# A gated block of eight layers on eight cores: conv taps times a diagonal of the row statistic, router logits in one product

## The chip, the cores and the metric

The kernel runs on one Trainium2 chip. Each of its 8 cores works on one batch element of the same program, with its own inputs and no traffic between cores. A core has TensorE (PE, matrix products into PSUM), VectorE (DVE), ScalarE (ACT), GpSimd (POOL) and SyncE (SP, here the DMA queue). The metric is the device time of the slowest core in microseconds (us), for one launch.

## The reference, cut to what matters

Inputs per batch element are x (128 tokens by 128 features) and a context of 77 rows by 128. Four residual steps follow each other:

```
x = x + tanh(g_xattn[0]) * cross_attention_0(context, query = layernorm(x))
x = x + tanh(g_ffn[0])   * ffn_0(layernorm(x))
x = x + tanh(g_xattn[1]) * cross_attention_1(layernorm(x), context)
x = x + tanh(g_ffn[1])   * ffn_1(layernorm(x))

def ffn_0(u):                                  # 8 experts, 2 taken for each token
    c = causal_depthwise_conv(u, 3 taps) + dw_bias
    c = silu(pw_w @ c + pw_b)
    y = u + c
    logits = y @ router_w.T + router_b
    rw = softmax of the two largest logits, spread over the 8 experts
    ye = silu(y @ expert_w[e].T + expert_b[e]) for each expert e
    h = rmsnorm(y + (sum_e rw[e] * ye[e]) @ out_w.T + out_b) * norm_w
    return h + gelu(h @ ff_down.T + b) @ ff_up.T + b
```

ffn_1 is a larger mixture: 64 experts in 8 groups, 8 taken for each token, squared ReLU, and a shared expert. The change touches ffn_0 up to its routing, and the products in front of it.

## The kernel before, in words

Every engine has its own instruction list, written out by hand, in the order of the code; semaphores tie the lists together. There is no planner: what stands in a list in front of a waiting instruction is done first, what stands behind it waits too. All inputs are loaded by DMAs at the start, on SyncE's queue.

The program's stages, each named by the tiles that end them:

- **Statistics and scores.** `head` (x, x transposed, context transposed) lands; TensorE multiplies the context with x transposed (`scores`), ScalarE centres x into `xc`.
- **G.** `att_n` is the normalised attention, `gated_merge` the gated merge matrix. `G = att_n.T @ gated_merge` (L613) is copied to SBUF by VectorE (L482). Then `x1 = xc + ctx.T @ G` is built in one PSUM bank (`x1_ps`) and its transpose in another (`x1T_ps`, residual by an identity product, L624).
- **Row statistic.** ScalarE squares and sums x1 (L378), GpSimd raises the sum to -1/2 (L306, `rstd`). Since x1 is centred, `rstd * x1` is the layernorm.
- **Taps.** Three products `x1_T.T @ (pw_T * dwk[k])` (one for each conv tap, `tap2`, `tap1`, `tap0`) run before the statistic is known. Each comes out with tokens on partitions, is multiplied by `rstd` for each partition while it leaves PSUM (ScalarE for taps 2 and 0, L388; VectorE for tap 1, L491), and is turned by TensorE into `pw_ps` with a shift of 0, 1 or 2 columns. `keep_warm` issues products of ones that nobody reads; one stands in front of the turn of tap 2 and one in front of that of tap 1.
- **y.** ScalarE takes silu of `pw_ps` (`s_T`, L391), VectorE makes `u_T = x1_T * rstd` (rstd as a row, turned by TensorE, L494) and `y_T = s_T + u_T` (L506).
- **Logits.** `logits0_ps` is filled by three products: the router bias as a product of a row of ones and `r0b` (1 row, early, between the x1 residual and G's use), `u_T` by the router matrix (after the taps), `s_T` by the router matrix (after silu).
- **Experts.** Four one-row products put the expert bias into four banks (`eb`), then `y_T` is multiplied with four pairs of experts (`ez_ps`, eight passes, L613). ScalarE takes silu of each bank (L396), VectorE multiplies it by the routing weight (`es_w`, L523), TensorE turns and sums the eight (`comb`, L624).
- **Routing.** VectorE takes the 8 sorted logits (`max`, L510) and a copy (`lv`, L511) from PSUM, `mid` is minus half the sum of the best two; ScalarE takes tanh (`th`), VectorE makes `rw` (L518).

A product on fp32 data is two passes in the trace (two MATMUL records, with two LDWEIGHTS); a turn, a product with `is_transpose`, is one.

## Time and profile before

| | |
|---|---|
| runs | 42.36, 43.06, 44.20 us (median 43.06) |
| the profiled execution | 42.31 us |
| its span on the slowest core (core 1) | 40.5 us; all cores 39.9 to 40.5 us |
| span of core 0 | 40.1 us |
| granted TensorE clock in the records | 1.000 on cores 0 to 5, 0.997 and 0.998 on 6 and 7 |
| busy share of the span | TensorE 91%, VectorE 58%, ScalarE 58%, GpSimd 23% |
| chain that ended last | TensorE 85%, VectorE 3%, ScalarE 2%, GpSimd 1% |
| DMA | 6.07 MB; all of it moved in the first 23 us, but for the output |

The difference of 1.8 us between 42.31 and 40.5 lies around the span. TensorE's share is high because the code fills its waits with products nobody reads, and because passes overlap in the records; so it is read from the timeline what each stage waits for, and not from the share. A line of the timeline is a run of like instructions: start, time from the first's start to the last's end, engine, line, operation, tiles, shape, count, and in brackets idle time of the engine ahead of it with its releaser.

### The profile page before, as it was taken

What the parts mean: (1) busy time and instruction counts of PE and PEld (TensorE: products, weight loads), DVE (VectorE), ACT (ScalarE), POOL (GpSimd) and SP (SyncE); (2) the same over time, 40 slices, a digit from 0 to 9 for tenths busy, and PEclk for the clock granted to TensorE, in tenths of its full rate; (3) what the DMA queues carried; (4) which work ended last, traced back from release to release, by engine and by line L of the source; (5) the groups of instructions that cost most, each with busy time, mean ns of one, the idle gap of its engine ahead of it and who ended that gap; (6) DMA issues with size and microseconds to landing.
All of it is one profiled execution on the core that took longest, in us unless ns stands there. A gap on an engine that the chain in (4) does not pass through costs nothing.

```text
span 40.5 us, 826 instructions; the slowest of 8 cores (39.9 to 40.5 us)
## 1 busy us (share of the span) xinstructions
PE 36.8 (91%) x273; PEld 31.8 (78%) x273; DVE 23.4 (58%) x92; ACT 23.3 (58%) x55; POOL 9.3 (23%) x33
## 2 busy tenths in 40 slices
PE   2999999989999999999979999999999999999500
PEld 2657868868788789975827999999999999999300
DVE  2306693924957961672683458889999996000300
ACT  2904869366409995348995389999699760000000
POOL 3604704039400000803100470009450000000000
PEclk9999999999999999999999999999999999999999
DMA  0297794999898999999989710000000000000001
GB/s 0 31 281 55 94 219 124 314 277 306 254 294 262 340 297 339 395 362 291 352 275 378 310 60 0 0 0 0 0 16 0 0 0 0 0 0 0 0 23 42
DMA packets 1640, 6.07 MB, mean 150 GB/s; under 512 B 191, under 2 KB 868, under 8 KB 1508
## 3 DMA queue, kind: packets, MB, share of 16 engines
q1 hardware_dynamic: 1636, 6.02, 51.1%
q8 instruction: 2, 0.03, 0.4%
q14 instruction: 2, 0.02, 0.3%
HBM read 5.95 MB, written 0.07 MB: 149 GB/s over the span
## 4 chain that ended last, share of the span: by engine, by line
PE 85%; DVE 3%; ACT 2%; issue 2%; POOL 1%; DVEq 0%
PE bank L613 29%; PE bank L768 19%; PE bank L775 18%; PE bank L635 13%; PE bank L624 6%; POOL rstd L306 1%; ACT att L415 1%; ACT squares L378 1%; DVE x2c_total L559 1%; DVE x_out L606 1%; DVE neg_scores L551 1%; PE bank L619 1%; DVE neg_top L552 1%; DVEq L267 0%; DVEq L605 0%
## 5 line engine op out<-in xcount | busy, mean ns | idle before, releaser
L768 PE MATMUL bank<-x3c_T,up_sb 128*128 128x128 f32 x68 | 8.3, 276 | 0.0
L635 PE MATMUL bank<-const-bfloat16-1.0 128*128 128x256 bf16 x37 | 7.4, 355 | 0.8 <-PEq L851 0.8
L768 PEld LDWEIGHTS bank<-x3c_T,up_sb 128*128 128x128 f32 x68 | 7.9, 192 | 0.0
L775 PE MATMUL bank<-down_sb,hid 128*128 128x128 f32 x64 | 7.5, 275 | 0.0
L775 PEld LDWEIGHTS bank<-down_sb,hid 128*128 128x128 f32 x64 | 7.3, 192 | 0.0
L359 ACT ACT_TABLE_LOAD x5 | 6.4, 1283 | 0.8 <-PEq L851 0.7
L598 DVE TENSOR_TENSOR hid<-sq,c_T 128x512 f32<-128x512 f32 x8 | 6.2, 834 | 0.0
L635 PEld LDWEIGHTS bank<-const-bfloat16-1.0 128*128 128x128 bf16 x37 | 4.6, 132 | 2.0 <-issue 0.7
L426 ACT ACTIVATE relu<-bank 128x512 f32<-128x512 f32 (+1 forms) x9 | 5.0, 562 | 0.6 <-PE bank L768 0.6
L306 POOL TENSOR_TENSOR rstd<-ssq,neg_half 128x1 f32<-128x1 f32 x4 | 2.3, 565 | 12.7 <-ACT squares L378 12.7
L429 ACT ACTIVATE sq<-relu 128x512 f32<-128x512 f32 (+1 forms) x7 | 4.2, 600 | 0.2
L352 POOL TENSOR_TENSOR sq<-relu 128x512 f32<-128x512 f32 x2 | 2.1, 1040 | 3.5 <-ACT relu L426 3.5
L606 DVE SCALAR_TENSOR_TENSOR x_out<-bank,esum,x3s 128x128 f32<-128x128 f32 x1 | 0.4, 351 | 4.1 <-PE bank L775 4.1
L378 ACT ACTIVATE squares<-bank 128x129 f32<-128x129 f32 x4 | 1.1, 279 | 2.0 <-PE bank L613 2.0
L613 PE MATMUL bank<-expT,y_T 128*128 128x256 f32 x8 | 2.0, 389 | 0.0
L613 PEld LDWEIGHTS bank<-expT,y_T 128*128 128x128 f32 x8 | 1.4, 190 | 0.2
L523 DVE TENSOR_TENSOR es_w<-es,rw 128x256 f32<-128x256 f32 x4 | 1.5, 422 | 0.1
L396 ACT ACTIVATE es<-bank 128x256 f32<-128x256 f32 x4 | 1.4, 377 | 0.1
L624 PE MATMUL bank<-ident,es_w 128*128 128x128 f32 x8 | 1.3, 283 | 0.0
L455 DVE BATCH_NORM_STATS2 bn<-head 128x6 f32<-128x128 f32 x1 | 0.3, 294 | 1.7 <-DMA head<-head_in 1.7
L624 PEld LDWEIGHTS bank<-ident,es_w 128*128 128x128 f32 x8 | 0.9, 141 | 0.5 <-issue 0.3
L388 ACT ACTIVATE conv_taps<-bank,rstd 128x128 f32<-128x128 f32 x2 | 0.7, 368 | 0.6 <-POOL rstd L306 0.6
(193 smaller groups left out, 58.5 us busy)
## 6 DMA issues: line engine op xcount, KB each, us to landing
down_sb<-down_w SPq DMA_DIRECT2D x1, 2176.0 KB, 18.3
up_sb<-up_w SPq DMA_DIRECT2D x2, 768.0 KB, 11.6
up_sb<-up_w SPq DMA_DIRECT2D x1, 640.0 KB, 8.5
expT<-expert_T SPq DMA_DIRECT2D x1, 512.0 KB, 5.4
xattn<-xattn_in SPq DMA_DIRECT2D x1, 321.0 KB, 6.4
ffn<-ffn_in SPq DMA_DIRECT2D x1, 225.0 KB, 4.3
head<-head_in SPq DMA_DIRECT2D x1, 178.5 KB, 2.5
xattn<-xattn_in SPq DMA_DIRECT2D x1, 128.0 KB, 3.3
```

What stands on the lines that cost most here:

```text
L306: signal(g.tensor_tensor(rstd[:, n:n + 1], var, neg_half[:], ALU.pow), rstd_name)
L352: g.tensor_tensor(sq[:, cols], relu[:, cols], relu[:, cols], ALU.mult).then_inc(squared_pool, 1)
L359: a.preload_act_table(function)
L378: signal(a.activation(squares[:, n, :], src, ACT.Square, scale=scale, accum_out=ssq[:, n:n + 1]), name)
L426: a.activation(relu[:, cols], z_bank[n % Z_BANKS][:, 0:cols.stop - cols.start], ACT.Relu).then_inc(relu_done, 1)
L429: a.activation(sq[:, cols], relu[:, cols], ACT.Square).then_inc(squared_act, 1)
L598: v.tensor_tensor(hid[:, (n - 1) * GW:n * GW].rearrange("p (j t) -> p j t", t=P), sq[:, group_slice(n)].rearrange("p (j t) -> p j t", t=P) ...
L613: last = mm(dst, a_, b_, start=start, stop=stop)
L624: return mm(dst, src, ident[0:rows, 0:rows], start=start, stop=stop, is_transpose=True)
L635: mm(bank[spare][:, 0:2 * P], bf16_ones[:, 0:P], bf16_ones, start=True, stop=True)
L768: last = mm(dst, up_sb[:, at:at + P], x3c_T[:], start=True, stop=True)
L775: last = mm(routed_ps, hid[:, at:at + P], down_sb[:, SH + at:SH + at + P], start=n == 1 and j == 0, stop=n == GROUPS and j == JB - 1)
```

## The change

1. The turn of the x residual (`xc` into `x1T_ps`) moves in front of G, and the second `keep_warm` there issues 9 instead of 10.
2. The one-row product for the router bias goes; VectorE adds `r0b` while it reads the logits (an add, then `max` on its result, instead of `max` and a copy that both read PSUM).
3. Taps 2 and 1 are copied by ScalarE unscaled, before the statistic; VectorE makes `rstd_diag = ident * rstd`, and two full products with the diagonal take the place of two turns. Tap 0 is still scaled on ScalarE and turned. The two single `keep_warm` between the taps go. Two of the tap banks are others.
4. The product of `u_T` with the router matrix goes, and the one of `s_T` becomes one of `y_T`.
5. The two small `g_ffu` operations on VectorE move from in front of `y_T` to behind the copy of `comb_T`.

```diff
--- before.py
+++ after.py
@@ -156,6 +156,7 @@
 
         x1_T = sb("x1_T", [P, P])
         conv_taps = sb("conv_taps", [P, KD, D])
+        rstd_diag = sb("rstd_diag", [P, P])
         u_T = sb("u_T", [P, P])
         s_T = sb("s_T", [P, P])
         y_T = sb("y_T", [P, P])
@@ -211,7 +212,7 @@
         ksum_ps, scores_ps = bank[2][:, 0:LK], bank[3][:, 0:LK]
         ez_ps = [bank[n][:, 0:CW] for n in range(CHUNKS)]
         G_ps, rstd_row_ps, pw_ps, comb_ps = bank[4][0:LK, 0:DX], bank[5][:, 2 * P:3 * P], bank[4][:, 0:P], bank[4][:, 0:P]
-        taps_ps = bank[2][:, P:2 * P], bank[6][:, P:2 * P], bank[4][:, P:2 * P]
+        taps_ps = bank[0][:, P:2 * P], bank[6][:, P:2 * P], bank[2][:, P:2 * P]
         x1_ps, x1T_ps = bank[5][:, 0:DX], bank[6][:, 0:P]
         x2_ps, x2T_ps = x1_ps, x1T_ps
         logits0_ps, bias_ps, out_ffd_ps = bank[7][:, 0:E0], bank[3][:, 3 * P:3 * P + 1], bank[2][:, 0:HID + 1]
@@ -243,7 +244,7 @@
         once = {name: sem(name) for name in (
             "first_const ones_ready gl_ones_ready ident_ready consts_ready eps_ready mask_ready gates_ready merge_scaled merge_gated merge_b_ready "
             "G_pad rms_eps_ready b_row_ready b_mean_ready ones_row_ready neg_mean_ready x_centred xc_mean_ready pwk_ready ffd_ready g_norm_ready ffu_mean g_ffu_ready "
-            "tap0_done tap1_done tap2_done tap_by_act tap_by_dve ksum_done scores_done scores_read ln0_stats ln0_mean ln0_var ln0_rstd shifted_ready att_exp att_ready KT_done V_done KT_copied V_mean "
+            "tap0_done tap1_done tap2_done tap_copied tap0_scaled diag_ready ksum_done scores_done scores_read ln0_stats ln0_mean ln0_var ln0_rstd shifted_ready att_exp att_ready KT_done V_done KT_copied V_mean "
             "V_centred G_done G_copied x1_done WK_done WK_copied bqK_copied bias_ready conv_bias_ready "
             "ln1_ssq ln1_rstd x1T_done x1T_copied rstd_row_done uT_ready pw_done silu_ready y_ready yb_ready logits0_done "
             "mid_ready tanh_ready rw_ready ez_done es_ready weighted comb_done "
@@ -382,10 +383,12 @@
             act.wait_ge(conv_loaded, 16)
             wait(act, "bias_ready")
             signal(a.activation(conv_bias[:], bias_ps, ACT.Identity, bias=pwb), "conv_bias_ready")
+            for k in (2, 1):
+                wait(act, f"tap{k}_done")
+                a.activation(conv_taps[:, k, :], taps_ps[k], ACT.Copy).then_inc(once["tap_copied"], 1)
             wait(act, "ln1_rstd")
-            for k in (2, 0):
-                wait(act, f"tap{k}_done")
-                a.activation(conv_taps[:, k, :], taps_ps[k], ACT.Copy, scale=rstd[:, 1:2]).then_inc(once["tap_by_act"], 1)
+            wait(act, "tap0_done")
+            signal(a.activation(conv_taps[:, 0, :], taps_ps[0], ACT.Copy, scale=rstd[:, 1:2]), "tap0_scaled")
             wait(act, "pw_done")
             wait(act, "conv_bias_ready")
             signal(a.activation(s_T[:], pw_ps, ACT.Silu, bias=conv_bias[:]), "silu_ready")
@@ -486,9 +489,9 @@
                 v.tensor_scalar(pwk[:, k, :], pw_T, dwk[:, k:k + 1], None, ALU.mult).then_inc(once["pwk_ready"], 1)
             wait(dve, "x1T_done")
             signal(v.tensor_copy(x1_T[:], x1T_ps), "x1T_copied")
+            wait(dve, "ident_ready")
             wait(dve, "ln1_rstd")
-            wait(dve, "tap1_done")
-            signal(v.tensor_scalar(conv_taps[:, 1, :], taps_ps[1], rstd[:, 1:2], None, ALU.mult), "tap_by_dve")
+            signal(v.tensor_scalar(rstd_diag[:], ident[:], rstd[:, 1:2], None, ALU.mult), "diag_ready")
             wait(dve, "rstd_row_done")
             wait(dve, "x1T_copied")
             signal(v.tensor_tensor(u_T[:], x1_T[:], rstd_row_ps, ALU.mult), "uT_ready")
@@ -496,10 +499,6 @@
             dve.wait_ge(ffu_loaded, 16)
             link(v.bn_stats(ffu_bn[:], ffu[:]))
             signal(v.bn_aggr(ffu_mv[:], ffu_bn[:]), "ffu_mean")
-            wait(dve, "ffu_mean")
-            wait(dve, "gates_ready")
-            v.tensor_scalar(g_ffu[:, 0:D], ffu[:], ffu_mv[:, 0:1], tg[0:HID + 1, 2:3], ALU.subtract, ALU.mult).then_inc(once["g_ffu_ready"], 1)
-            v.tensor_scalar(g_ffu[:, MEAN_AT:], ffu_mv[:, 0:1], tg[0:HID + 1, 2:3], None, ALU.mult).then_inc(once["g_ffu_ready"], 1)
 
             wait(dve, "silu_ready")
             wait(dve, "uT_ready")
@@ -507,9 +506,8 @@
 
             wait(dve, "logits0_done")
             dve.wait_ge(once["consts_ready"], 4)
-            mark(v.max(top0[:, 0:8], logits0_ps))
-            mark(v.tensor_copy(lv[:, 0:E0], logits0_ps))
-            own()
+            link(v.tensor_tensor(lv[:, 0:E0], logits0_ps, r0b, ALU.add))
+            link(v.max(top0[:, 0:8], lv[:, 0:E0]))
             signal(v.tensor_scalar(mid[:], top0[:, 0:1], top0[:, 1:2], -0.5, ALU.add, ALU.mult), "mid_ready")
             link(v.match_replace(mr0[:], top0[:].rearrange("p (a b) -> p a b", b=8)[:, :, 0:2], lv[:], PICKED))
             mark(v.tensor_scalar(half[:], mr0[:, 0:E0], IS_PICKED, 0.5, ALU.is_ge, ALU.mult))
@@ -525,6 +523,10 @@
             signal(v.tensor_scalar(yb_T[:], y_T[:], out_b, None, ALU.add), "yb_ready")
             wait(dve, "comb_done")
             signal(v.tensor_copy(comb_T[:], comb_ps), "comb_copied")
+            wait(dve, "ffu_mean")
+            wait(dve, "gates_ready")
+            v.tensor_scalar(g_ffu[:, 0:D], ffu[:], ffu_mv[:, 0:1], tg[0:HID + 1, 2:3], ALU.subtract, ALU.mult).then_inc(once["g_ffu_ready"], 1)
+            v.tensor_scalar(g_ffu[:, MEAN_AT:], ffu_mv[:, 0:1], tg[0:HID + 1, 2:3], None, ALU.mult).then_inc(once["g_ffu_ready"], 1)
 
             wait(dve, "ffd_done")
             signal(v.tensor_copy(hp_mean[:], ffd_ps[:, HID:]), "hp_mean_ready")
@@ -623,10 +625,6 @@
                 rows = src.shape[0]
                 return mm(dst, src, ident[0:rows, 0:rows], start=start, stop=stop, is_transpose=True)
 
-            def tap(k, **group):
-                late = KD - 1 - k
-                return turned(pw_ps[:, late:], conv_taps[0:P - late, k, :], **group)
-
             bf16_ones = nc.const_aps.tensor(1.0, (P, 2 * P), BF16)
 
             def keep_warm(spare, n):
@@ -645,20 +643,17 @@
             pe.wait_ge(head_loaded, 16)
             product(ksum_ps, ones_pp[:], ctx_T, "ksum_done")
             product(scores_ps, x_T, ctx_T, "scores_done")
-            keep_warm(5, 10)
+            keep_warm(5, 9)
+            wait(pe, "ident_ready")
+            wait(pe, "x_centred")
+            turned(x1T_ps, xc[:, 0:D], stop=False)
             pe.wait_ge(once["eps_ready"], 5)
             wait(pe, "merge_gated")
             wait(pe, "att_ready")
             product(G_ps, att_n[:], gated_merge[:], "G_done")
 
-            wait(pe, "ident_ready")
-            wait(pe, "x_centred")
             wait(pe, "xc_mean_ready")
             product(x1_ps, ident[:], xc[:], stop=False)
-            turned(x1T_ps, xc[:, 0:D], stop=False)
-            pe.wait_ge(conv_loaded, 16)
-            wait(pe, "rms_eps_ready")
-            product(logits0_ps, ones_pp[0:1, :], r0b[0:1, :], stop=False)
             pe.wait_ge(xattn0_loaded, 16)
             wait(pe, "b_row_ready")
             wait(pe, "b_mean_ready")
@@ -666,6 +661,8 @@
             wait(pe, "G_copied")
             product(x1_ps, ctx_in, G[:], "x1_done", start=False)
             product(x1T_ps, G[:, 0:D], ctx_in, "x1T_done", start=False)
+            pe.wait_ge(conv_loaded, 16)
+            wait(pe, "scores_read")
             product(bias_ps, pw_T, dwb, "bias_ready")
             keep_warm(4, 2)
 
@@ -675,27 +672,23 @@
                 product(taps_ps[k], x1_T[:], pwk[:, k, :]).then_inc(once[f"tap{k}_done"], 1)
             wait(pe, "ln1_rstd")
             signal(turned(rstd_row_ps, rstd[:, 1:2].broadcast_to([P, P])), "rstd_row_done")
-            keep_warm(1, 1)
-            pe.wait_ge(once["tap_by_act"], 1)
-            tap(2, stop=False)
-            keep_warm(1, 1)
-            wait(pe, "tap_by_dve")
-            tap(1, start=False, stop=False)
-            pe.wait_ge(once["tap_by_act"], 2)
-            signal(tap(0, start=False), "pw_done")
-
-            wait(pe, "uT_ready")
-            product(logits0_ps, u_T[:], r0_T, start=False, stop=False)
-            wait(pe, "scores_read")
+            pe.wait_ge(once["tap_copied"], 1)
+            wait(pe, "diag_ready")
+            product(pw_ps, conv_taps[:, 2, :], rstd_diag[:], stop=False)
+            pe.wait_ge(once["tap_copied"], 2)
+            product(pw_ps[:, 1:], conv_taps[0:P - 1, 1, :], rstd_diag[0:P - 1, 0:P - 1], start=False, stop=False)
+            wait(pe, "tap0_scaled")
+            signal(turned(pw_ps[:, 2:], conv_taps[0:P - 2, 0, :], start=False), "pw_done")
+
             wait(pe, "conv_bias_ready")
             pe.wait_ge(eb_loaded, 16)
             for n in range(CHUNKS):
                 expert_bias(n)
 
-            wait(pe, "silu_ready")
-            product(logits0_ps, s_T[:], r0_T, "logits0_done", start=False)
+            wait(pe, "rms_eps_ready")
+            wait(pe, "y_ready")
+            product(logits0_ps, y_T[:], r0_T, "logits0_done")
             pe.wait_ge(exp_loaded, 16)
-            wait(pe, "y_ready")
             for n in range(CHUNKS):
                 product(ez_ps[n], y_T[:], expT[:, n * CW:(n + 1) * CW], start=False).then_inc(once["ez_done"], 1)
             wait(pe, "mid_ready")
```

TensorE's list around G, before (names: `xc` the centred x, `conv,ones_pp` the one-row bias product, `G,xattn` the use of G):

```order
L635 MATMUL bank<-const-bfloat16-1.0 128x256 x10
L613 MATMUL bank<-gated_merge,att_n 77x130 [waits att_ready,merge_gated,eps_ready]
L613 MATMUL bank<-xc,ident 128x130 [waits xc_mean_ready,x_centred,ident_ready]
L624 MATMUL bank<-ident,xc 128x128
L613 MATMUL bank<-conv,ones_pp 128x8 [waits rms_eps_ready,conv_loaded]
L613 MATMUL bank<-G,xattn 128x130 [waits ones_row_ready,b_mean_ready,G_copied,b_row_ready,xattn0_loaded]
```

and now:

```order
L633 MATMUL bank<-const-bfloat16-1.0 128x256 x9
L626 MATMUL bank<-ident,xc 128x128 [waits x_centred,ident_ready]
L615 MATMUL bank<-gated_merge,att_n 77x130 [waits att_ready,merge_gated,eps_ready]
L615 MATMUL bank<-xc,ident 128x130 [waits xc_mean_ready]
L615 MATMUL bank<-G,xattn 128x130 [waits ones_row_ready,b_mean_ready,G_copied,b_row_ready,xattn0_loaded]
```

The turn stands where the tenth warm-up stood, and between the residual product and the use of G nothing is left.

TensorE's list from the statistic to the experts, before (`tap_by_act`, `tap_by_dve`: a scaled tap is in SBUF):

```order
L624 MATMUL bank<-ident,rstd 128x128 [waits ln1_rstd]
L635 MATMUL bank<-const-bfloat16-1.0 128x256
L624 MATMUL bank<-ident,conv_taps 128x128 [waits tap_by_act]
L635 MATMUL bank<-const-bfloat16-1.0 128x256
L624 MATMUL bank<-ident,conv_taps 128x127 [waits tap_by_dve]
L624 MATMUL bank<-ident,conv_taps 128x126 [waits tap_by_act]
L613 MATMUL bank<-conv,u_T 128x8 [waits uT_ready]
L613 MATMUL bank<-eb,ones_pp 128x256 [waits eb_loaded,conv_bias_ready,scores_read]
L613 MATMUL bank<-eb,ones_pp 128x256 x3
L613 MATMUL bank<-conv,s_T 128x8 [waits silu_ready]
L613 MATMUL bank<-expT,y_T 128x256 [waits y_ready,exp_loaded]
```

and now:

```order
L626 MATMUL bank<-ident,rstd 128x128 [waits ln1_rstd]
L615 MATMUL bank<-rstd_diag,conv_taps 128x128 [waits diag_ready,tap_copied]
L615 MATMUL bank<-rstd_diag,conv_taps 128x127 [waits tap_copied]
L626 MATMUL bank<-ident,conv_taps 128x126 [waits tap0_scaled]
L615 MATMUL bank<-eb,ones_pp 128x256 [waits eb_loaded,conv_bias_ready]
L615 MATMUL bank<-eb,ones_pp 128x256 x3
L615 MATMUL bank<-conv,y_T 128x8 [waits y_ready,rms_eps_ready]
L615 MATMUL bank<-expT,y_T 128x256 [waits exp_loaded]
```

Two turns are two full products that wait for the diagonal, and the logits wait for `y_T`, where they waited for silu.

VectorE's list from `y_T` to the routing weights, the piece of the difference:

```order
-L506 TENSOR_TENSOR y_T<-s_T,u_T 128x128
-L510 MAX top<-bank 128x8
-L511 COPY lv<-bank 128x8
-L513 TENSOR_SCALAR mid<-top 128x1
+L505 TENSOR_TENSOR y_T<-s_T,u_T 128x128
+L509 TENSOR_TENSOR lv<-bank,conv 128x8
+L510 MAX top<-lv 128x8
+L511 TENSOR_SCALAR mid<-top 128x1
```

`max` now reads what the instruction ahead of it wrote, and waits for it.

## Rows read from the trace of the kernel before

**Rows 1.** From the page: the chain that ended last, by line.

```profile
PE bank L613 29%; PE bank L768 19%; PE bank L775 18%; PE bank L635 13%; PE bank L624 6%; POOL rstd L306 1%; ACT att L415 1%; ACT squares L378 1%; DVE x2c_total L559 1%; DVE x_out L606 1%; DVE neg_scores L551 1%; PE bank L619 1%; DVE neg_top L552 1%; DVEq L267 0%; DVEq L605 0%
```

**Rows 2.** Timeline, core 1, around G: start, duration, engine, operation, tiles, count, idle before.

```profile
4.27 2.34 PE L635 MATMUL bank<-const-bfloat16-1.0 128*128 128x256 bf16 x10
6.41 0.64 PE L613 MATMUL bank<-gated_merge,att_n 128*77 128x130 f32 x2
...
7.36 0.38 PE L613 MATMUL bank<-conv,ones_pp 1*128 1x8 f32 x2
7.67 0.49 PE L613 MATMUL bank<-G,xattn 97*128 97x130 f32 x2
...
5.91 0.26 DVE L475 TENSOR_SCALAR att_n<-att,inv_total 128x77 f32<-128x77 f32 x1
...
7.08 0.29 DVE L482 COPY G<-bank 77x130 f32<-77x130 f32 x1 [0.58 <-PE bank L613]
...
8.42 0.29 DVE L488 COPY x_T<-bank 128x128 f32<-128x128 f32 x1 [0.34 <-PE bank L613]
```

**Rows 3.** Timeline, core 0, the same place.

```profile
7.28 0.49 PE L613 MATMUL bank<-G,xattn 97*128 97x130 f32 x2
...
6.74 0.29 DVE L482 COPY G<-bank 77x130 f32<-77x130 f32 x1 [0.27 <-PE bank L613]
```

**Rows 4.** Timeline, core 1, the taps; the first row is a window that splits the group.

```profile
8.86 0.35 PE L613 MATMUL bank<-pwk,x_T 128*128 128x128 f32 x1
...
8.86 0.91 PE L613 MATMUL bank<-pwk,x_T 128*128 128x128 f32 x6
...
10.11 0.44 PE L624 MATMUL bank<-ident,conv_taps 127*128 127x127 f32 x2
...
8.78 0.58 POOL L306 TENSOR_TENSOR rstd<-ssq,neg_half 128x1 f32<-128x1 f32 x1 [2.04 <-ACT squares L378]
...
8.20 0.28 ACT L378 ACTIVATE squares<-bank 128x129 f32<-128x129 f32 x1 [0.72 <-PE bank L613]
...
9.42 0.75 ACT L388 ACTIVATE conv_taps<-bank,rstd 128x128 f32<-128x128 f32 x2 [0.56 <-POOL rstd L306]
```

**Rows 5.** Timeline, core 1, from the gated tap sum to the expert products.

```profile
10.61 0.71 PE L613 MATMUL bank<-eb,ones_pp 1*128 1x256 f32 x8
11.25 0.39 PE L613 MATMUL bank<-conv,s_T 128*128 128x8 f32 x2
11.49 1.97 PE L613 MATMUL bank<-expT,y_T 128*128 128x256 f32 x8
...
10.59 0.37 ACT L391 ACTIVATE s_T<-bank,conv_bias 128x128 f32<-128x128 f32 x1 [0.42 <-PE bank L624]
...
10.90 0.20 DVE L502 TENSOR_SCALAR g_ffu<-ffu_mv,tg 33x1 f32<-33x1 f32 x1
11.03 0.27 DVE L506 TENSOR_TENSOR y_T<-s_T,u_T 128x128 f32<-128x128 f32 x1
```

**Rows 6.** Timeline, core 1, routing; narrow windows split the groups of four.

```profile
11.68 0.17 DVE L510 MAX8 top<-bank 128x8 f32<-128x8 f32 x1 [0.38 <-PE bank L613]
11.77 0.15 DVE L511 COPY lv<-bank 128x8 f32<-128x8 f32 x1
11.95 0.21 DVE L513 TENSOR_SCALAR mid<-top 128x1 f32<-128x1 f32 x1
...
12.87 0.76 DVE L523 TENSOR_TENSOR es_w<-es,rw 128x256 f32<-128x256 f32 x2
...
13.92 0.42 DVE L523 TENSOR_TENSOR es_w<-es,rw 128x256 f32<-128x256 f32 x1
...
13.51 0.38 ACT L396 ACTIVATE es<-bank 128x256 f32<-128x256 f32 x1
```

**Rows 7.** Timeline, core 1, VectorE behind the experts.

```profile
15.91 0.16 DVE L530 COPY hp_mean<-bank 128x1 f32<-128x1 f32 x1 [0.75 <-PE bank L613]
```

**Rows 8.** Timeline, core 1, ten warm-ups later on.

```profile
19.24 1.28 PE L635 MATMUL bank<-const-bfloat16-1.0 128*128 128x256 bf16 x10
```

## The prediction

> **What bounds the kernel now.** The first view is the page's chain of waits by line [rows 1]: of the 40.5 us span 85% is TensorE, most of it L613, the helper of all small products. That says little by itself, since products nobody reads fill the waits. So the second view is the timeline of the first 15 us, engine by engine, read for one question at each hand-over: what did the late instruction really wait for. Five hand-overs lie where the change works. The rest of the program is untouched and hangs on `comb_T` in one chain, so I take a shift at the expert sum as a shift of the end.
>
> First, G. On core 1 `att_n` is ready at 5.91 + 0.26 = 6.17 us, but ten warm-ups from 4.27 take 2.34 us and G starts at 6.41 [rows 2]. Its copy ends at 7.08 + 0.29 = 7.37, and the product that uses it starts only at 7.67, 0.30 later; on core 0 the copy ends at 6.74 + 0.29 = 7.03 and the product starts at 7.28, 0.25 later [rows 3]. Between them stands the one-row bias product at 7.36 [rows 2]. The same kind of hand-over without it, VectorE's copy of `x1_T` to the first tap, takes 8.86 - (8.42 + 0.29) = 0.15 [rows 2, 4].
>
> Second, the taps. Six passes end at 8.86 + 0.91 = 9.77; the first takes 0.35, so the other five end 0.11 apart: tap 2 at 9.33, tap 1 at 9.55, tap 0 at 9.77. The statistic is there at 8.78 + 0.58 = 9.36, and ScalarE's two scaled taps fill 9.42 to 10.17. The last turn ends at 10.11 + 0.44 = 10.55 [rows 4]. So the last tap is late because its products are, not because of the statistic.
>
> Third, y and logits. `s_T` ends at 10.59 + 0.37 = 10.96, and `y_T` is made from 11.03 to 11.30. The `s_T` product could start at 11.0 but starts at 11.25, when the eight one-row expert-bias passes from 10.61 are through; the expert products follow at 11.49 [rows 5].
>
> Fourth, the eight expert passes end at 11.49 + 1.97 = 13.46 [rows 5]; the last silu runs from 13.51 to 13.89, the last `es_w` from 13.92 [rows 6]. Fifth, the routing weights open `es_w` at 12.87. Two `es_w` take 0.76 and one 0.42, so they stand 0.34 apart at best; the fourth could start at 12.87 + 3 x 0.34 = 13.89. The two chains are within 0.03 of each other [rows 6]: whichever gets later sets the end.
>
> **The change part by part** (core 1, the slowest; plus is slower).
>
> (a) *Turn in front of G, a warm-up less.* The turn is one pass in place of one pass; warm-ups are 0.21 to 0.23 apart there (2.34 for ten) [rows 2], so G still starts at about 6.41. What it leaves behind G is not waited for, since `G_copied` is. 0.00; bounds: -0.09, if the turn is shorter than a warm-up and G follows `att_n` by 0.15, and +0.1, if `xc` were late.
>
> (b) *Bias product gone.* The use of G follows its copy by 0.15 instead of 0.30: -0.15 on core 1, and 0.25 - 0.15 = -0.10 on core 0 [rows 2 to 4]. Bounds: 0, if the five semaphores that the product waits for, not the one-row product, make the 0.30, and -0.25 at the other end. I take -0.15, as the row of the tap is the same hand-over. Everything up to the statistic moves with it, the squares that start at 8.20 [rows 4] too.
>
> (c) *Taps.* ScalarE now makes three evictions behind tap 2. The nearest unscaled one from PSUM is the square at 0.28, a scaled one takes 0.37 [rows 4]. Tap 2: 9.37 to 9.65, tap 1: 9.65 to 9.93, tap 0 scaled: 9.93 to 10.30 if they don't overlap at all, 9.80 to 10.17 if they do as much as `tap 0`'s own arrival allows. TensorE's side: the diagonal starts about 9.42, as ScalarE did behind the statistic, and takes some 0.29 like the copy of `x1_T` [rows 2, 4]: 9.71. First pass 0.15 later, 9.86, ends after 0.35 at 10.21; three more at 0.11 give 10.54, the turn of tap 0 one more, 10.65, against 10.55. The two removed warm-ups were not in the way. +0.10. Bounds: 0 (ScalarE's route with full overlap), and +0.33 (three evictions of 0.37 in a row from 9.36 end at 10.47, the turn 0.38 behind it at 10.85, less 10.55 = 0.30, and 0.03 for a hand-over).
>
> (d) *g_ffu out of the way.* `y_T` starts 0.07 behind `s_T`, and a 0.20 us `g_ffu` from 10.90 is still running [rows 5]; the last `es_w` starts 0.03 behind its silu [rows 6]. So -0.02, bounds -0.04 and 0. In its new place it fits into VectorE's 0.75 us idle ahead of 15.91 [rows 7]; without that cover it would cost the 0.20 and its larger sibling, some 0.5.
>
> (e) *Logits wait for y.* `y_T` would end at 11.30 + 0.10 - 0.02 = 11.38. The product then starts 0.15 later at most (as above), 0.05 at least, say 0.12: 11.50, against 11.25. Here is the cost that the taps did not have before: silu had 0.25 of slack behind the expert biases, and `y_T` has none. So (c) to (e) together are +0.25 at the logits and, since the expert products stand behind them in the list, +0.25 there. The expert biases end by 11.25 whatever happens, as the `u_T` product ahead of them is gone. Bounds of the three together: +0.05 and +0.55.
>
> (f) *VectorE's add.* Now `mid` starts at 11.95, 0.31 behind the end of the logits (11.25 + 0.39 = 11.64). `max` and the copy overlap (11.68, 11.77), `mid` follows the copy's end by 0.03. After: 0.04, an add of 0.15 (as the copy), 0.04, `max` 0.17, 0.04, together 0.44 [rows 6]: +0.13. The first `es_w` has 0.03 of slack, so +0.10 on the path. Bounds: 0 and +0.15.
>
> Sum at the expert sum on core 1: 0 - 0.15 + 0.25 + 0.10 = **+0.20 us**; on core 0 it is +0.25. The removed `u_T` product, `scores_read` at another place and the other banks cost nothing: nobody waits there, and each tap bank's last reader is long done.
>
> **The rivals.**
>
> *A small loss (forecast).* +0.20 on 42.31 is 42.5 for an execution like the profiled one.
>
> *A small gain.* The bias product cost 0.25, the hand-over to the logits is 0.05, ScalarE's evictions overlap and the diagonal is no limit. Then -0.25 + 0.05 + 0.05 = -0.15: 42.2. For it: two small products and three warm-ups fewer on the busiest engine. Against: none of them but the bias product stood in front of something late.
>
> *ScalarE's queue.* The order is tap 2, tap 1, tap 0, all behind the products; without overlap (c) is +0.33 and the sum +0.43: 42.7. For it: the two scaled ones stand 0.37 apart, no overlap at all. Against: the second one waited for its product at 9.77.
>
> *Slower, beyond 2%: TensorE's clock falls.* Ten warm-ups take 2.34 us at 4.27 and 1.28 us at 19.24 [rows 2, 8]: the lower level (1.2 GHz) and the upper (2.4 GHz) by their spacing, although the records name a granted clock of 1.00 for both. The change takes out three warm-ups and makes TensorE idle for some 0.4 us before `y_T`. If the level fell there, the eight expert passes (1.97) would take twice as long, and what follows them a while too: at least +1.7, 44.2. It decides from the point where the engine's idle time between 9.7 and 11.5 makes the chip lower the clock. Against: 0.4 us is little beside the busy stretches on both sides, and no row here shows a fall behind such a pause. The Trainium skill (TensorE: Matmul & The Clock Gate, Part 4: PE-mode transpose) says that transposes don't count as TensorE's activity for the clock as products do. By that rule four product passes in place of two turns make up for warm-ups lost, and I lower this rival's chance a little.
>
> *The change doesn't do what it says.* Only the turn in front of G is of that kind: with `att_n` ready at 6.17, G can't start before it [rows 2]. It is in (a), at 0.
>
> **How the numbers follow.** Chances: small loss 50%, small gain 22%, ScalarE's queue 16%, clock 5%, and 7% for something that none of them names, half on each side. The first three cases are all within 2% (0.86 us, about what a measurement of this kernel can tell from no change). So faster by over 2%: 0.04; slower by over 2%: 0.07; within: 0.89. For the time: the profiled execution took 42.31, the median shown is 43.06, and the four executions shown (42.31, 42.36, 43.06, 44.20) have a median of 42.7. I put the sum on that: 42.7 + 0.2 = **42.9 us**. The range runs from the small gain on an execution like the profiled one, 42.2, to ScalarE's queue on one like the median, 43.06 + 0.43 = 43.5; the clock case is outside.
>
> **What would show it.** (b) right: the use of G starts 0.15 behind its copy. (c): the last turn ends about 1.8 us behind the start of the first tap, before 10.55 - 8.86 = 1.69. (e): logits start after `y_T` ends and TensorE idles ahead of them; the expert products are 0.1 later on core 1. (f): `mid` starts 0.43 to 0.44 behind the logits, and the last `es_w` more than 0.1 behind its silu, where it was 0.03. Wrong would be: `es_w` still tied to the silus, or expert passes 0.4 apart.

## The result, and the profile after

The changed kernel takes 42.47 us (median of 22 runs, 42.34 to 44.52), the kernel before, run beside it, 42.35 us (median of 22, 41.99 to 45.0). The ratio is 1.0044 with a 95% interval of 1.0026 to 1.0062: no change by the 2% bound, but the whole interval lies above 1, so the change loses 0.0044 x 42.35 = 0.19 us (0.11 to 0.26). The forecast was +0.20 on the sum, within 2%, and 42.9 us as the time. The sum held. The time did not, and nor did what it says: 42.9 lies below the 43.06 shown as the median before, so read against that number it names a small gain, where the kernel lost.

First the cores (span, granted clock), since one of them stands apart.

```profile
core: us from the first to the last instruction, mean granted TensorE clock
core 0: 40.3 us, clock 1.000
core 1: 40.3 us, clock 0.995
...
core 3: 41.2 us, clock 1.000
...
core 7: 40.6 us, clock 1.000
```

Core 3 is 0.9 us longer than core 0. TensorE's timeline of both says why (start, duration, engine, operation, tiles, count, idle before); core 0 first:

```profile
3.33 0.68 PE L615 MATMUL bank<-head,ones_pp 128*128 128x77 f32 x2
...
6.27 0.42 PE L615 MATMUL bank<-gated_merge,att_n 128*77 128x130 f32 x2 [0.52 <-DVE att_n L478]
...
7.16 0.46 PE L615 MATMUL bank<-G,xattn 97*128 97x130 f32 x2 [0.25 <-DVE G L485]
...
8.32 0.91 PE L615 MATMUL bank<-pwk,x_T 128*128 128x128 f32 x6
9.06 0.27 PE L626 MATMUL bank<-ident,rstd 128*128 128x128 f32 x1
9.35 0.68 PE L615 MATMUL bank<-rstd_diag,conv_taps 128*128 128x128 f32 x4
9.87 0.27 PE L626 MATMUL bank<-ident,conv_taps 126*128 126x126 f32 x1
10.07 0.71 PE L615 MATMUL bank<-eb,ones_pp 1*128 1x256 f32 x8
11.02 0.36 PE L615 MATMUL bank<-conv,y_T 128*128 128x8 f32 x2 [0.23 <-DVE y_T L505]
11.23 1.97 PE L615 MATMUL bank<-expT,y_T 128*128 128x256 f32 x8
```

and core 3:

```profile
3.61 0.68 PE L615 MATMUL bank<-head,ones_pp 128*128 128x77 f32 x2 [0.34 <-DMA head<-head_in]
...
6.65 0.64 PE L615 MATMUL bank<-gated_merge,att_n 128*77 128x130 f32 x2
...
7.76 0.76 PE L615 MATMUL bank<-G,xattn 97*128 97x130 f32 x2
```

The head landed 0.28 later there, and the same two products take 0.64 and 0.76 instead of 0.42 and 0.46: core 3 ran them at the lower clock level, like core 1 of the kernel before [rows 2], whose G took 0.64 too. Which core this meets changes from profile to profile: G takes 0.64 on cores 1 and 4 before, and 0.64 and 0.62 on cores 3 and 7 after. A comparison of two slowest cores would have mixed that in. So the readings below are medians over the undisturbed cores of each profile (mean granted clock 0.99 or more, G at the upper level), each timed from the start of its own first G pass. So measured, the end of `x_out` is at 31.832 before (6 cores, 31.829 to 31.840) and at 32.070 after (5 cores, 32.060 to 32.077): +0.238. On the chips of e1 to e8 most executions had cores at a lower granted clock, with e4 and e5 all of them, so for e3 to e8 no timed ratio is given, and e1 to e8 are read by undisturbed cores alone.

VectorE and ScalarE of core 0 after, in the stretch of the change:

```profile
5.86 0.26 DVE L478 TENSOR_SCALAR att_n<-att,inv_total 128x77 f32<-128x77 f32 x1
...
6.72 0.29 DVE L485 COPY G<-bank 77x130 f32<-77x130 f32 x1 [0.27 <-PE bank L615]
...
8.92 0.29 DVE L494 TENSOR_SCALAR rstd_diag<-ident,rstd 128x128 f32<-128x128 f32 x1 [0.74 <-POOL rstd L307]
...
10.58 0.29 DVE L505 TENSOR_TENSOR y_T<-s_T,u_T 128x128 f32<-128x128 f32 x1 [0.51 <-ACT s_T L394]
11.41 0.17 DVE L509 TENSOR_TENSOR lv<-bank,conv 128x8 f32<-128x8 f32 x1 [0.54 <-PE bank L615]
11.61 0.17 DVE L510 MAX8 top<-lv 128x8 f32<-128x8 f32 x1
11.82 0.21 DVE L511 TENSOR_SCALAR mid<-top 128x1 f32<-128x1 f32 x1
...
12.74 1.43 DVE L521 TENSOR_TENSOR es_w<-es,rw 128x256 f32<-128x256 f32 x4
```

```profile
8.81 0.50 ACT L388 ACTIVATE conv_taps<-bank 128x128 f32<-128x128 f32 x2 [0.49 <-PE bank L615]
9.32 0.37 ACT L391 ACTIVATE conv_taps<-bank,rstd 128x128 f32<-128x128 f32 x1
10.18 0.37 ACT L394 ACTIVATE s_T<-bank,conv_bias 128x128 f32<-128x128 f32 x1 [0.49 <-PE bank L626]
...
12.28 1.35 ACT L399 ACTIVATE es<-bank 128x256 f32<-128x256 f32 x4
```

The reader is to see four hand-overs. The use of G starts at 7.16, 0.15 behind its copy (6.72 + 0.29), where it was 0.25 [rows 3]. The last turn ends at 10.14, 1.82 behind the first tap, where it was 1.69 [rows 4]. TensorE idles before the product on `y_T`, and the expert passes queue behind it. And the last `es_w`, which starts 0.42 before 14.17, at 13.75, now stands 0.12 behind the last silu (12.28 + 1.35 = 13.63), where it was 0.03 [rows 6]: routing alone sets the end.

The events of all kernels, in us behind G's first pass (e1 to e8 and e10 are the experiments):

| | before | after | e1 | e2 | e3 | e4 | e5 | e6 | e7 | e8 | e10 |
|---|---|---|---|---|---|---|---|---|---|---|---|
| cores | 6 | 5 | 5 | 6 | 4 | 6 | 2 | 4 | 5 | 3 | 6 |
| use of G starts | 0.994 | 0.892 | 0.891 | 0.891 | 0.993 | 0.994 | 0.890 | 0.892 | 0.891 | 0.891 | 0.891 |
| first tap starts | 2.181 | 2.050 | 2.050 | 2.050 | 2.180 | 2.180 | 2.050 | 2.049 | 2.048 | 2.049 | 2.048 |
| last turn ends | 3.871 | 3.872 | 3.741 | 3.741 | 4.003 | 3.873 | 3.872 | 3.872 | 3.871 | 3.871 | 3.741 |
| `y_T` ends | 4.620 | 4.601 | 4.492 | 4.490 | 4.735 | 4.620 | 4.601 | 4.601 | 4.600 | 4.602 | 4.490 |
| expert passes start | 4.814 | 4.962 | 4.715 | 4.685 | 4.947 | 4.919 | 4.901 | 4.963 | 4.814 | 4.963 | 4.684 |
| `mid` starts | 5.271 | 5.551 | 5.169 | 5.141 | 5.403 | 5.374 | 5.487 | 5.420 | 5.402 | 5.550 | 5.140 |
| `x_out` ends | 31.832 | 32.070 | 31.727 | 31.703 | 31.962 | 31.935 | 32.000 | 31.982 | 31.916 | 32.069 | 31.701 |

Within one kernel the last row spreads by 0.002 to 0.029, by 0.047 in e7.

### The profile page after: what moved, and what is told of

It reads as the page before. It is cut to its first block, busy times and chain, and to the rows that moved or that the text cites. A ratio compares the mean times of both kernels' runs of the same rounds, so it can differ in the third digit from the quotient of the medians.

```text
span 41.2 us, 818 instructions; the slowest of 8 cores (40.0 to 41.2 us)
## 1 busy us (share of the span) xinstructions
PE 36.9 (89%) x268; PEld 31.7 (77%) x268; DVE 23.5 (57%) x92; ACT 23.3 (56%) x56; POOL 9.3 (23%) x33
## 4 chain that ended last, share of the span: by engine, by line
PE 76%; DMA 7%; DVE 4%; ACT 3%; issue 3%; POOL 1%; DVEq 0%
PE bank L615 29%; PE bank L761 19%; PE bank L768 17%; DMA head<-head_in 7%; PE bank L626 5%; PE bank L633 5%; POOL rstd L307 1%; ACT att L418 1%; ACT squares L379 1%; ACT s_T L394 1%; DVE x2c_total L561 1%; DVE x_out L608 1%; DVE neg_scores L553 1%; DVE y_T L505 1%; PE bank L621 1%
## 5 line engine op out<-in xcount | busy, mean ns | idle before, releaser
L633 PE MATMUL bank<-const-bfloat16-1.0 128*128 128x256 bf16 x34 | 6.7, 358 | 0.8 <-PEq L844 0.8
L615 PE MATMUL bank<-G,xattn 97*128 97x130 f32 x4 | 1.2, 380 | 0.0
```

The lines of the kernel that those rows point to most:

```text
L615: last = mm(dst, a_, b_, start=start, stop=stop)
L633: mm(bank[spare][:, 0:2 * P], bf16_ones[:, 0:P], bf16_ones, start=True, stop=True)
```

## The experiments

Theory A is the prediction's: the parts add up as in its sum, with the taps' cost partly hidden until the logits hang on `y_T`. Theory B: each part has its own price, whatever the others do. Four kernels (e1 to e4) take the parts one at a time into the kernel before. Three (e6 to e8) undo one of them in the changed kernel, and e5 moves a wait there. Two (e9, e10) follow what these found. Part (a) has no kernel of its own.

### e1: the one-row bias product left out

```
-            product(logits0_ps, ones_pp[0:1, :], r0b[0:1, :], stop=False)
...
-            product(logits0_ps, u_T[:], r0_T, start=False, stop=False)
+            product(logits0_ps, u_T[:], r0_T, stop=False)
```

Its two waits move behind the products where they are still needed; the router bias is missing from the logits.

> The kernel before without the one-row product for the router bias, and nothing in its place (the bias is left out of the logits). Theory (the one-row product delays the use of G): the product on G starts 0.15 us behind the end of G's copy in place of 0.25 to 0.30, the taps 0.13 earlier against G, the program 0.13 us shorter, a ratio of 0.997. Rival (the five semaphores of the product on G make the gap): the gap stays 0.25, the ratio is 1.000.

Measured: use of G -0.103, first tap -0.131, end -0.105; timed, a ratio of 1.0075 (0.9989 to 1.016), which settles nothing. Core 3, VectorE and TensorE:

```profile
6.68 0.29 DVE L482 COPY G<-bank 77x130 f32<-77x130 f32 x1 [0.27 <-PE bank L613]
```

```profile
7.11 0.46 PE L613 MATMUL bank<-G,xattn 97*128 97x130 f32 x2
```

The use stands 0.14 behind the copy. Its passes take 0.46 instead of 0.49 [rows 3], which is the 0.03 more at the first tap. The expert passes gain only 0.10, 0.03 less than in e2, and the trace says where: this kernel has the `rms_eps` wait at the product on `u_T`. With it `uT_ready` gets a semaphore instruction of its own, the weight load of that product starts at 3.504 behind G's first pass (core 3) where e2 has 3.445 (core 4), and the expert biases start at 3.826 where e2 has 3.796. So the 0.03 is a matter of this kernel's waits, and e2 is the cleaner price of the part.

### e2 and e10: the same two passes, from all 128 rows

```
-            product(logits0_ps, ones_pp[0:1, :], r0b[0:1, :], stop=False)
+            product(logits0_ps, ident[:], r0b, stop=False)
```

The sum is the same (identity times the bias in every row), with the same waits, the same place and as many passes.

> The kernel before with the router bias as a full 128-row product (identity times the bias, which lies broadcast on all partitions), at the same place: two passes, as the one-row product has. Theory (the switch between one-row and full products costs, not the passes): as without the product, the use of G 0.15 us behind the copy, 0.13 us shorter, 0.997. Rival (the passes and their weight loads in front of G's use cost): the gap stays 0.25 and the ratio is 1.000.

> The kernel of e2 once more, on the chip of e9, since its timed ratio (0.993 to 1.001) did not tell it from 1.000: 0.13 us shorter than the kernel before, 0.997, on undisturbed cores the end 31.70 us behind G.

Measured: end -0.129, on e10's chip -0.131. Timed, e2 gave 0.997 (0.9929 to 1.001), e10 0.9954 (0.9926 to 0.9982), which is -0.19 us (-0.31 to -0.08). Core 4 of e2, VectorE, then TensorE:

```profile
6.78 0.29 DVE L482 COPY G<-bank 77x130 f32<-77x130 f32 x1 [0.27 <-PE bank L613]
```

```profile
6.91 0.29 PE L613 MATMUL bank<-conv,ident 128*128 128x8 f32 x2
7.21 0.46 PE L613 MATMUL bank<-G,xattn 97*128 97x130 f32 x2
```

The product is still there, and takes 0.29; the one-row form took 0.38 [rows 2]. The use follows the copy by 0.14. So the price was neither the product nor its waits but the one-row form between full ones. TensorE's weight loads show the stall: those of the turn and of the bias product, core 1 of the kernel before, then core 4 of e2:

```profile
7.05 0.14 PEld L624 LDWEIGHTS bank<-ident,xc 128*128 128x128 f32 x1
7.36 0.29 PEld L613 LDWEIGHTS bank<-conv,ones_pp 1*128 1x128 f32 x2 [0.17 <-issue]
```

```profile
6.69 0.14 PEld L624 LDWEIGHTS bank<-ident,xc 128*128 128x128 f32 x1
6.80 0.30 PEld L613 LDWEIGHTS bank<-conv,ident 128*128 128x128 f32 x2
```

The one-row weights start 0.31 behind the turn's (on the undisturbed core 0 too, 6.96 against 6.65), with TensorE's weight loading idle for 0.17, and the full ones 0.11 behind. The Trainium skill (TensorEngine Tiling (Array Packing), Key Properties) says that changing the tiling mode drains TensorE. The trace agrees with such a stall, 0.13 us at the end of the program for one such product; that the one-row form is another tiling mode is argued from the fit, as no record names the mode. For a learner this is the find of the case: all that part (b) of the change gained could be had by one line, at no cost elsewhere.

### e3: the taps' part alone

```
+            for k in (2, 1):
+                wait(act, f"tap{k}_done")
+                a.activation(conv_taps[:, k, :], taps_ps[k], ACT.Copy).then_inc(once["tap_copied"], 1)
...
-            tap(2, stop=False)
+            product(pw_ps, conv_taps[:, 2, :], rstd_diag[:], stop=False)
```

with the diagonal, the tap banks and the three small warm-ups as in the change; the logits, the router bias and `g_ffu` stay as before.

> The kernel before with part 3 of the change alone (taps 2 and 1 copied early, diagonal, two full products, no warm-ups between). Theory A, as the prediction had it: the last turn ends 0.10 to 0.13 us later, but silu has 0.25 us of slack in front of the logits, so the expert products don't move: ratio 1.000. Theory B: the expert-bias passes stand behind the last turn in TensorE's list and move with it, so the whole program is 0.13 us longer: 1.003.

Measured: last turn +0.132, expert passes +0.133, end +0.130. Core 4, TensorE:

```profile
10.14 0.27 PE L627 MATMUL bank<-ident,conv_taps 126*128 126x126 f32 x1
...
10.47 0.71 PE L616 MATMUL bank<-eb,ones_pp 1*128 1x256 f32 x8
11.12 0.39 PE L616 MATMUL bank<-conv,s_T 128*128 128x8 f32 x2
```

Theory A's slack is not there. The expert-bias passes stand behind the last turn in TensorE's list, so a later turn pushes them, and with them the `s_T` product. Silu is ready 0.29 ahead of that product in both kernels (`s_T` ends at 4.276 and the product starts at 4.570 before, 4.410 and 4.703 here), but silu is not what the product waits for. Theory B holds.

### e4: the logits as one product on y, alone

```
-            product(logits0_ps, u_T[:], r0_T, start=False, stop=False)
...
-            product(logits0_ps, s_T[:], r0_T, "logits0_done", start=False)
+            product(logits0_ps, y_T[:], r0_T, "logits0_done", start=False)
```

> The kernel before with the product of u_T with the router matrix gone and that of s_T replaced by one of y_T (bias product kept). Theory: logits wait for y_T, the first expert pass starts 0.15 us later against G, and so does all behind it: 0.15 us longer, 1.0035. Rival (TensorE has two passes fewer and the expert biases end earlier, which pays the wait back): no change in the first expert pass, 1.000.

Measured: expert passes +0.105, end +0.103. Core 2, VectorE, then TensorE:

```profile
10.62 0.27 DVE L506 TENSOR_TENSOR y_T<-s_T,u_T 128x128 f32<-128x128 f32 x1
```

```profile
10.95 0.39 PE L613 MATMUL bank<-conv,y_T 128*128 128x8 f32 x2 [0.16 <-DVE y_T L506]
11.20 1.97 PE L613 MATMUL bank<-expT,y_T 128*128 128x256 f32 x8
```

The product starts 0.06 behind `y_T`. In the changed kernel it is 0.15 (11.02 against 10.87): something else is added there.

### e5: one wait instead of two on that product

In the changed kernel, the wait for the `rms_eps` memset (long done) moves from before the product on `y_T` to before the expert biases:

```
+            wait(pe, "rms_eps_ready")
...
-            wait(pe, "rms_eps_ready")
             wait(pe, "y_ready")
             product(logits0_ps, y_T[:], r0_T, "logits0_done")
```

> The changed kernel with one semaphore wait moved: the logits product on y_T waits for y_T alone, and the long-satisfied wait for the VectorE constant stands in front of the expert biases. Theory (in the changed kernel two waits on one product are split over a semaphore instruction of its own, 0.05 us, and the weight load; in e4 with one wait the load started 0.05 us behind y_T, in the changed kernel 0.115): the first expert pass and the end are 0.06 us earlier than in the changed kernel. Rival (a satisfied wait is free; the difference is the slower y_T addition, 0.29 against 0.27): no change.

Measured against after: expert passes -0.061, `mid` -0.064, end -0.070 (2 cores, 31.999 and 32.001). Core 0:

```profile
10.58 0.29 DVE L505 TENSOR_TENSOR y_T<-s_T,u_T 128x128 f32<-128x128 f32 x1 [0.52 <-ACT s_T L394]
```

```profile
10.93 0.39 PE L615 MATMUL bank<-conv,y_T 128*128 128x8 f32 x2
```

With two waits the trace has the late one as a semaphore instruction of its own, 0.051 us, and the product's weight load starts 0.115 behind `y_T`; with one it starts 0.052 behind. So a wait that holds nothing up costs 0.06 on the critical path, by its place in the list.

### e6: the router bias back in PSUM

The changed kernel, with the bias as a full product (e2's form) behind the `x1` residual, and `max` and the copy reading PSUM as before:

```
-            link(v.tensor_tensor(lv[:, 0:E0], logits0_ps, r0b, ALU.add))
-            link(v.max(top0[:, 0:8], lv[:, 0:E0]))
+            mark(v.max(top0[:, 0:8], logits0_ps))
+            mark(v.tensor_copy(lv[:, 0:E0], logits0_ps))
+            own()
```

> The changed kernel with the router bias put into the bank by a full 128-row product (identity times the bias) behind the x1 residual, and VectorE's max and copy straight from PSUM as before, so no add. Theory (the add and its wait cost 0.13 us in front of mid, of which 0.10 reach the path): mid starts 0.13 earlier behind the logits, the last es_w again 0.03 behind its silu, the program 0.10 us shorter than the changed one. Rival (the expert passes alone set the end): no change.

Measured against after: `mid` -0.131, end -0.088. Core 0, VectorE:

```profile
11.37 0.17 DVE L509 MAX8 top<-bank 128x8 f32<-128x8 f32 x1 [0.54 <-PE bank L616]
...
11.64 0.21 DVE L512 TENSOR_SCALAR mid<-top 128x1 f32<-128x1 f32 x1
```

`mid` stands 0.27 behind the start of `max` here and 0.41 behind the start of the add in the changed kernel (11.82 - 11.41). The end takes 0.088 of the 0.131: from there on the silus hold `es_w` back.

### e7: two logits products again

The changed kernel, with the `u_T` product in front of the expert biases and the `s_T` product behind them; VectorE's add stays.

```
+            product(logits0_ps, u_T[:], r0_T, stop=False)
...
-            product(logits0_ps, y_T[:], r0_T, "logits0_done")
+            product(logits0_ps, s_T[:], r0_T, "logits0_done", start=False)
```

> The changed kernel with the logits again in two products (u_T, then s_T), the bias still added on VectorE. Theory (the wait for y_T costs 0.15 us at the first expert pass): first expert pass 0.15 us earlier against G, the program 0.14 shorter. Rival (with the slower taps silu's slack behind the expert biases is used up, so the wait for y_T is not what counts): under 0.05 us.

Measured against after: expert passes -0.148, `mid` -0.149, end -0.154. Core 0:

```profile
10.83 0.39 PE L615 MATMUL bank<-conv,s_T 128*128 128x8 f32 x2
11.08 1.97 PE L615 MATMUL bank<-expT,y_T 128*128 128x256 f32 x8
```

The one product fewer does bring the expert biases forward: they start 3.802 behind G's first pass in the changed kernel and 3.926 here. But the product on `y_T` can't start before `y_T` is there, so those 0.12 become idle time of TensorE, and the later start costs 0.15 net.

### e8: g_ffu back in its old place

The changed kernel with both `g_ffu` instructions behind `bn_aggr` again.

```
+            v.tensor_scalar(g_ffu[:, 0:D], ffu[:], ffu_mv[:, 0:1], tg[0:HID + 1, 2:3], ALU.subtract, ALU.mult)
+            v.tensor_scalar(g_ffu[:, MEAN_AT:], ffu_mv[:, 0:1], tg[0:HID + 1, 2:3], None, ALU.mult)
```

> The changed kernel with the two g_ffu operations back in front of y_T. Theory (they delay y_T by what is left of the last one): y_T and the end 0.04 us later than in the changed kernel. Rival (VectorE overlaps them with y_T): no change.

Measured against after: 0.00 at `y_T` and at the end. Core 0, VectorE:

```profile
10.35 0.20 DVE L505 TENSOR_SCALAR g_ffu<-ffu_mv,tg 33x1 f32<-33x1 f32 x1
10.57 0.29 DVE L509 TENSOR_TENSOR y_T<-s_T,u_T 128x128 f32<-128x128 f32 x1
```

`g_ffu` ends at 10.55, as silu does: `s_T` ends at 10.17 + 0.37 = 10.54 here too. In the kernel before, `g_ffu` ends 0.15 behind `s_T`. The collision in [rows 5] exists only where the taps end early: `y_T` starts 0.072 behind `s_T` before and 0.070 in e2, but 0.033 in e3, which has `g_ffu` in its old place.

### e9: e2, with early waits taken off late products

The same thought as e5, tried at five products of the kernel before: waits that are long met move to an earlier instruction, so that the late semaphore is meant to be the product's only one.

```
-            keep_warm(5, 10)
+            keep_warm(5, 8)
             pe.wait_ge(once["eps_ready"], 5)
             wait(pe, "merge_gated")
+            keep_warm(5, 2)
             wait(pe, "att_ready")
```

and likewise at the use of G (bias product behind the `b_mean` wait), the first tap, the gelu product and the turn of `x2c`.

> The kernel of e2 (the one before, bias as a full product) with satisfied waits moved ahead of earlier products, so that five TensorE products that stand behind a fresh result (G, the use of G, the first tap, the product on gelu, the product on P_T) wait for that one semaphore. Theory (a second wait on a TensorE product costs 0.06 us whenever the fresh result is the one that goes into the separate semaphore instruction, as e5 showed for the logits): 0.06 us at each of the five, so the use of G to the end 0.24 us shorter than in e2, G itself 0.06 earlier behind att_n; about 0.43 us shorter than the kernel before, a ratio of 0.990. Rival (only the logits product was late for that reason): the same as e2, 0.997.

Measured: 41.94 us (41.85 to 42.05, 6 runs) against 42.37 (16 runs), ratio 0.9909 (0.9881 to 0.9938), -0.39 us (-0.50 to -0.26): shorter than the kernel before, although within the 2% bound. e10, on the same chip without the five moves, took 42.15 (median of 13). Timed here from the end of `att_n`, the ends of `x_out` are 31.980 before, 31.849 in e10 and 31.730 in e9: the five moves are worth 0.12 where 0.30 was expected. G's first pass starts 0.09 earlier behind `att_n` and G's copy ends 0.06 earlier, but that is lost at its use. Core 1, VectorE, TensorE and GpSimd:

```profile
6.72 0.29 DVE L482 COPY G<-bank 77x130 f32<-77x130 f32 x1 [0.20 <-PE bank L613]
```

```profile
6.24 0.45 PE L613 MATMUL bank<-gated_merge,att_n 128*77 128x130 f32 x2
...
7.00 0.36 PE L613 MATMUL bank<-conv,ident 128*128 128x8 f32 x2
7.21 0.47 PE L613 MATMUL bank<-G,xattn 97*128 97x130 f32 x2
```

```profile
6.54 0.21 POOL L331 TENSOR_SCALAR G<-merge_b_sum 1x1 f32<-1x1 f32 x1
```

The bias product now waits for GpSimd's `b_mean`, ready at 6.75, and then goes through a second semaphore instruction (to 6.94). It starts only at 7.00, and the use of G 0.20 behind its copy (7.01). First tap and `P_T` bring 0.06 each, the gelu product nothing: the 33-row product there loads its weights 0.15 behind gelu with one wait as with several.

The timed gains are larger than the traced ones, 0.19 against 0.13 in e10 and 0.39 against 0.25 in e9. The undisturbed cores leave out those whose G takes 0.64, and there the gains are larger too. From the end of `att_n` to the end of `x_out` they take 32.34 and 32.35 before (cores 1 and 4), 32.16 and 32.17 in e10 (cores 1 and 6), 31.98 and 32.00 in e9 (cores 2 and 7): 0.18 and 0.36 less. The time is that of the slowest core, so such cores would set it; that they did in every timed execution is not shown.

## Why the prediction was right or wrong

**(a) Turn in front of G: 0.** Right: from `att_n`'s end to the end of G's copy is 0.892 in both kernels.

**(b) Bias product gone: -0.15 on core 1, -0.10 on core 0.** Measured -0.103 at the use of G, -0.131 at the first tap, and e2 -0.129 at the end. The cause is the one-row form. Core 1's 0.30 [rows 2] was a reading at the lower clock level, where core 0's 0.25 was undisturbed; with core 0's, -0.10, the part was 0.03 short, since I did not look at the length of the passes behind. For a core like core 1 the -0.15 itself was right: where G takes 0.62 to 0.64, the use followed the copy by 0.30 and 0.32 before (cores 1 and 4) and by 0.14 to 0.15 after (cores 3 and 7).

**(c) Taps: +0.10.** Measured +0.132 (e3), and the predicted 1.8 from first tap to last turn is 1.82. ScalarE's two unscaled evictions take 0.50 together, with 0.28 for one: they overlap by 0.05, the second starting 0.04 behind its product. TensorE is the bound: diagonal ready at 9.21, first pass at 9.35, last turn done at 10.14.

**(d) g_ffu: -0.02.** The size was right, the reason wrong: `y_T` ends 0.323 behind `s_T`, before 0.344, but e8 puts this on the later taps, not on the move. The move is worth nothing, and costs nothing in its new place.

**(e) Logits wait for y; (c) to (e) together +0.25 at the expert passes.** Measured +0.148 - (-0.129) = +0.277. A step behind it failed: I said that before the change silu had 0.25 of slack that hid the taps' cost. e3 shows all of (c) reaching the end with the logits as they were, since the expert biases ahead of the `s_T` product follow the last turn. The real split is +0.13 for (c) and +0.15 for (e) (e7), of which 0.06 is a second wait (e5). The total did not hang on that step, so it is no luck: the sum went by `y_T`, forecast 0.08 later and measured 0.11 (4.490 in e2, 4.601 after), and by the hand-over to the logits, forecast 0.12 and measured 0.15 (0.06 with one wait).

**(f) VectorE's add: +0.13 at `mid`, +0.10 at the end.** Measured +0.131 and +0.088 (e6). `mid` starts 11.82 - (11.02 + 0.36) = 0.44 behind the logits, as said.

At the end of the program the parts add to -0.129 (e2) + 0.130 (e3) + 0.154 (e7) + 0.088 (e6) = +0.243; whole it is +0.238, where the prediction had +0.25 for core 0. For core 1 it had +0.20; from the end of `att_n` to the end of `x_out`, core 7 after takes 32.52 and cores 1 and 4 before 32.34 and 32.35, +0.17, but that is one core against two.

**The rivals.** A small gain needed a hand-over of 0.05 and no price for the diagonal: with e5's hand-over of 0.06 the first was near, the second was not. ScalarE's queue fell: its last tap is done at 9.32 + 0.37 = 9.69, and TensorE comes to the turn of it only at 9.87. The clock did not fall: the eight expert passes take 1.97 as before [rows 5], behind an idle time of 0.23.

**How the numbers follow: this step failed.** The forecast added +0.20 to 42.7, the median of four executions of which two (43.06 and 44.20) lay well above; 22 runs give 42.35. The base was 0.35 too high, more than the effect. The sum on the right base is 42.35 + 0.20 = 42.55, against 42.47. And it was inconsistent: the shown median of 43.06 was kept as the reference, a lower one taken as the base, so that a loss of 0.20 came out as a number below the reference. The profiled execution (42.31) and the lowest shown run (42.36) agreed within 0.05; that agreement was the better base.

## What to carry to other kernels

Price a small product by its form and by its list of waits, not only by its passes: a one-row product between full ones cost 0.13 us here, and a second wait, though long met, 0.06 on the logits product and on the first tap and `P_T`, but nothing on the gelu product. Merging two products that have operands of different age makes both wait for the later one; here the passes saved came back as idle time, and two products were 0.15 shorter. And base a forecast on the executions that agree with each other and with the profiled one, then check that its number stands on the same side of the reference as its sum.

## What the runs showed of the hardware

- The same two 128x8 passes take 0.38 as one-row and 0.29 as full product, and the passes behind them 0.49 and 0.46; 0.13 us in all [rows 2, 3], e2. The one-row weights start 0.31 behind those of the turn ahead, the full ones 0.11.
- A second wait on a TensorE instruction is recorded as a semaphore instruction of 0.051 us; the weight load then starts 0.115 instead of 0.052 behind the producer (e5).
- Two of ScalarE's unscaled evictions of 128x128 from PSUM overlap by 0.05 (two in 0.50, one in 0.28), where the second starts as soon as its product is there; the one scaled by `rstd` behind them starts at 9.32, as they end (9.31). Whether two scaled ones would overlap is open: of the two in 0.75 [rows 4] the second had to wait for its product, which ended at 9.77.
- At the lower clock level G and its use take 0.64 and 0.76 instead of 0.42 and 0.46 (core 3 after), while the core's granted clock reads 1.000: the spacing of the passes tells the level at the start of a span, the column doesn't.
